# A twelve-stage transformer forward: the shared expert in half precision with its first group ahead of the stage border, and four gate banks in the last dense stage

**Profiler page.** The page is one execution under the profiler, slowest core; times in us unless marked ns, Lnnn a source line. Parts: engine busy times, 40 slices in busy tenths (PEclk is TensorE's granted clock), DMA queues, the critical chain, the costliest instruction groups (busy, mean ns, idle before and its releaser), DMA issues.

```text
span 2204.6 us, 35748 instructions
## 1 busy us (share of the span) xinstructions
PE 1987.3 (90%) x12400; PEld 1331.5 (60%) x12400; DVE 1452.5 (66%) x4611; ACT 1103.5 (50%) x2793; POOL 744.6 (34%) x767
## 2 busy tenths in 40 slices
PE   7888988998999999888899999878888898999889
PEld 4555556776565564565546778556665466666746
DVE  7665546555575557787732876699787775767753
ACT  4333333756433332587711565678687323778322
POOL 3222134100222232235532565566353432011253
PEclk9999999999999999999999999999999999999999
DMA  8999701100100002101142445400140100000100
GB/s 284 334 332 349 258 5 53 59 20 1 63 1 1 1 1 93 40 21 62 48 197 91 141 146 149 163 1 1 60 146 13 39 1 15 2 2 1 42 1 38
DMA packets 40449, 180.55 MB, mean 82 GB/s; under 512 B 6832, under 2 KB 24496, under 8 KB 37136
## 3 DMA queue, kind: packets, MB, share of 16 engines
q1 hardware_dynamic: 32640, 157.17, 20.9%
q0 software_dynamic: 7632, 21.11, 2.7%
HBM read 155.06 MB, written 98.89 MB: 115 GB/s over the span
## 4 chain that ended last, share of the span: by engine, by line
PE 60%; DVE 22%; ACT 9%; issue 4%; POOL 4%; DMA 1%; POOLq 0%; DVEq 0%; another core or an unknown queue 0%; SPq 0%; ACTq 0%
PE ps L248 40%; PE ps L814 4%; ACT BIG L898 3%; PE ps L799 3%; PE ps L2121 3%; DVE BIG L858 3%; ACT BIG L348 2%; PE ps L833 2%; DVE XN L305 2%; PE ps L2133 1%; PE ps L322 1%; PE ps L316 1%; DVE SML L289 1%; PE ps L3603 1%; DVE SML L2947 1%
## 5 line engine op out<-in xcount | busy, mean ns | idle before, releaser
L248 PE MATMUL ps<-BIG 128*128 128x256 f16 (+2 forms) x1616 | 327.5, 352 | 15.0 <-DVE BIG L2749 5.6
L898 ACT ACTIVATE BIG<-BIG,SML 128x256 f32<-128x256 f32 (+1 forms) x768 | 315.2, 482 | 23.3 <-DVE SML L858 23.2
L248 PEld LDWEIGHTS ps<-BIG 128*128 128x128 f16 (+1 forms) x1616 | 216.4, 135 | 106.4 <-issue 64.8
L348 ACT ACTIVATE BIG<-ps 128x512 f32<-128x512 f32 (+1 forms) x336 | 175.7, 560 | 149.4 <-PE ps L814 133.7
L814 PE MATMUL ps<-CST,BIG 128*128 128x128 f32 x1408 | 210.8, 283 | 41.1 <-ACT BIG L898 25.6
L706 POOL TENSOR_TENSOR BIG<-BIG 128x512 f16<-128x512 f32 x120 | 141.6, 1182 | 266.2 <-ACT BIG L640 235.6
L814 PEld LDWEIGHTS ps<-CST,BIG 128*128 128x128 f32 x1408 | 156.2, 143 | 113.5 <-issue 61.2
L248 PE MATMUL ps<-XN,BIG 128*128 128x512 f16 x864 | 195.5, 380 | 10.2 <-ACT BIG L617 6.0
L858 DVE CUSTOM_DVE_ANT_0 BIG<-ps,BIG 128x256 f32<-128x256 f32 x512 | 181.0, 419 | 32.0 <-PE ps L799 31.1
L252 POOL TENSOR_SCALAR SML<-SML 128x4 f32<-128x4 f32 (+1 forms) x92 | 24.4, 266 | 456.6 <-DVE SML L292 187.8
L248 PE MATMUL ps<-WA,XT 128*128 128x256 f32 (+2 forms) x576 | 135.2, 375 | 24.4 <-DVE X L2293 6.4
(11 more groups left out here) (418 smaller groups left out, 3894.2 us busy)
## 6 DMA issues: line engine op xcount, KB each, us to landing
slots<-in_zeros SPq DMA_DIRECT2D x28, 2640.0 KB, 67.1
WA<-slots SPq DMA_DIRECT2D x95, 132.0 KB
BIG<-in_l1e SPq DMA_DIRECT2D x2, 4224.0 KB
BIG<-spread SPq DMA_DIRECT2D x16, 512.0 KB, 6.3
BIG<-in_l0e SPq DMA_DIRECT2D x8, 768.0 KB, 8.4
BIG<-in_ctxT SPq DMA_DIRECT2D x8, 512.0 KB, 6.6
BIG<-in_ctxT SPq DMA_DIRECT2D x16, 256.0 KB, 3.0
BIG<-in_ctx SPq DMA_DIRECT2D x16, 256.0 KB, 3.5
```

The source lines that it names most:

```text
L248: m = T.e.matmul(ps, l, r, start=i == 0, stop=i == len(pairs) - 1)
L348: return q.e.activation(o, i, ACT.Copy) if q is A else q.e.tensor_copy(o, i)
L898: A.e.activation(s[:, q, 0:kn[q]], s[:, q, 0:kn[q]], ACT.Exp, bias=mx[:, q:q + 1], scale=-1.0, accum_out=c["SUM"][b % 2][:, at_sum:at_sum ...
```

**Old kernel.**

| what | value |
|---|---|
| median of three executions (lowest, highest) | 2196.73 us (2196.61, 2201.77) |
| the profiled execution | 2206.42 us |
| its span, first to last instruction | 2204.6 us |
| busy share of the span: PE, DVE, ACT, POOL | 90%, 66%, 50%, 34% |
| mean granted PE clock | 0.981 |
| chain that ended last: PE, DVE, ACT | 60%, 22%, 9% |
| stage 2, 573 to 846 us: PE busy | 267.63 of 273 |
| shared expert of stage 5, 1123 to 1208 us: PE, DVE, ACT, POOL busy | 84.93, 20.82, 11.46, 30.79 of 85 |
| stage 8, 1720 to 1760 us: PE, DVE busy | 33.99, 34.90 of 40 |
| start of stage 11, 2099 to 2140 us: PE, POOL busy | 31.81, 29.30 of 41 |

**Computes.**

```
# stage 5, L1_ffn: 32 experts of 128 columns, 4 per token, and one shared expert of 512 columns
logits = flat @ router_w.T + router_bias            # softmax, top 4, weights over their sum
h = silu(flat @ gate_w[e].T) * (flat @ up_w[e].T)
out = sum over the 4 experts of weight * (h @ down_w[e].T)
out = out + silu(flat @ sgate_w.T) * (flat @ sup_w.T) @ sdown_w.T
# stage 11, L3_ffn: 1,024 columns
return relu(x @ w1 + b1) @ w2 + b2
```

**Change tried.** Stage 5. Group 0 of the shared expert stays float32; its blocks m = 0 and 1 (gate and up) are issued inside stage 4's tail where 24 of 26 warming matmuls stood, and block 2 in `idle(4)` where 4 stood. The shared weights are split into float16 hi and lo meanwhile, and groups 1 to 3 use three float16 products for one float32 product. Their input is split by ACT (`upper_5`) and DVE (`lower_5`), their hidden values by ACT (`hidden_high`) and DVE (`hidden_low`). The exponential for the routing weights moves from ACT's start of the stage to the second block of group 2. SP loads the experts in four pieces: the last two wait, for group 0's down products and for the last gate products, since their places hold data of the shared expert.

Stages 2, 8 and 11. The first blocks of the next stage's first unit are issued ahead of its fence in the places of warming matmuls: blocks 0 and 1 of stages 2 and 8, the gates of blocks 0 to 3 of stage 11. Stage 11 has a ring of four gate banks and takes its groups in the order 2, 1, 0, 3.

```
-    ("ob", 1, 7): 12, ("xn", 5, 3): 26, ("idle", 4): 4, ("xn", 8, 2): 8, ("idle", 7): 13, ("idle", 10): 12
+    ("xn", 5, 3): 2
...
 def idle(p):
+            elif p == 10:
+                b = 7
...
+            if p in (1, 7):
+                begin_ahead(p + 1, 1)
+            if p == 4:
+                begin_ahead(5, 2)
+            if p == 10:
+                for m in range(4):
+                    begin_ahead(11, m)
             warm(b, "idle", p)
...
+        def begin_ahead(p, m):
+            if p == 11:
+                ring = F11["rings"][0]
+                waits(T, *S10["ring"].freed[ring.which[ring.i % 4]])
+                unit_pe(p, F11["it"], F11["order"][0][1], m, *F11["rings"], True)
...
+            waits(T, ("max", before, c["np"] - 1, 3))
+            if p == 5:
+                shared_gates_pe(F5, 0, m, *F5["rings"])
+            else:
+                unit_pe(p, it, g, m, *(F2 if p == 2 else F8)["rings"])
...
 def project_pe(c, b, OB, pairs):
+            if p == 1 and b == B - 1:
+                begin_ahead(2, 0)
 def post_out_pe(c, b, pairs):
+                if p == 4 and b == B - 1:
+                    for m in range(2):
+                        begin_ahead(5, m)
+                if p == 7 and b == B - 3:
+                    begin_ahead(8, 0)
...
 def dense(...):
-                        order=[(0, g) for g in range(NG)], parts=...)
+                        order=[(0, g) for g in groups(p)], parts=...,
+                        rings=[Banks(marks, (0, 1) if bias is None else range(4)), Banks(marks, (2, 3))])
...
 def l1_ffn_sp(c):
-            for lo in range(10, EXPERTS, 11):
-                l1_experts(lo, lo + 11)
+            l1_experts(10, 21)
+            l1_experts(21, 25)
+            waits(SP, ("down", "sh", 0, 1))
+            l1_experts(25, 28)
+            waits(SP, ("gate", "sh", NG - 1, 3), ("upp", "sh", NG - 1, 3))
+            l1_experts(28, EXPERTS)
             waits(SP, ("scat", NT - 1, 3))
...
+        def shared_pairs(c, w, g, m):
+            if g == 0:
+                return [(sx[:, k, tok(m)], XT[:, k, 0:GT]) for k in range(2)]
+            x = c["x16"][:, g - 1, :, :, :]
+            return [z for k in range(2) for z in ((hi[:, w, k, tok(m)], x[:, 0, k, :]), (lo[:, w, k, tok(m)], x[:, 0, k, :]),
+                                                  (hi[:, w, k, tok(m)], x[:, 1, k, :]))]
+        def shared_gates_pe(c, g, m, RG, RU):
+            waits(T, ("w5",), *([("wlo", 5, 0), ("x16", 5, g)] if g else []))
...
+        def shared_down_pe(c, g, RD):
+                waits(T, *([("lo", "sh", g, 3), ("wlo", 5, 1)] if g else [("hid", "sh", 0, 3)]))
...
 def l1_ffn_act(c):
+                    waits(A, ("gate", "sh", g, m), *([("lo", "sh", g if m >= 2 else g - 1, (m - 2) % 4)] if g > 1 or m >= 2 else []))
+                    A.e.activation(c["SB"][m % 2], bank("gate", "sh", g, m), ACT.Silu, scale=c["r"]["bk"][:, 0:1])...
```

More of the change, by code:

```diff
@@ L334, in idle @@
                 b = 0
[L335 to L336 removed]
+            elif p == 10:
+                b = 7
+            elif p in (0, 3):
+                b, before = {0: S0.get("RY"), 3: S3.get("ring")}[p].take(("idle", p))
                 waits(T, *before)
@@ L568, in units_pe @@
                     for m in range(nh):
[L569 to L574, removed]
-                        group(PS[b], it["gate"](m, g)).then_inc(*T.sig("gate", it["tag"], g, m))
-                        if not relu:
-                            b, before = RU.take(("upp", it["tag"], g, m), ("hid", it["tag"], g, m))
-                            waits(T, *before)
-                            group(PS[b], it["up"](m, g)).then_inc(*T.sig("upp", it["tag"], g, m))
+                        if (it["tag"], g, m) not in ahead:
+                            unit_pe(p, it, g, m, RG, RU, relu)
                         if background is not None:
@@ L1168, in post_out_dve @@
                 logits_dve(2, NG - 2)
+            if after(p) == 5 and b == B - 1:
+                next(split_5("dve"))
             if b % 2 and after(p) is not None and not ends_later(after(p), b // 2):
@@ new lines, in shared_gates_pe, with shared_down @@
+        def shared_gates_pe(c, g, m, RG, RU):
+            waits(T, ("w5",), *([("wlo", 5, 0), ("x16", 5, g)] if g else []))
+            for w, ring, name, free in ((0, RG, "gate", "silu"), (1, RU, "upp", "hid")):
+                b, before = ring.take((name, "sh", g, m), (free, "sh", g, m))
+                waits(T, *before)
+                group(PS[b], shared_pairs(c, w, g, m)).then_inc(*T.sig(name, "sh", g, m))
+        def shared_down(c, g, t):
+            if g == 0:
+                sd = W[5]["sd"].rearrange("p (k n) -> p k n", k=4)
+                return [(c["H0"][:, x, tok(t)], sd[:, x, :]) for x in range(4)]
+            h = c["h16"][:, g % 2, :, :, :]
+            return [(h[:, x, m, tok(t)], c["dn16"][y][:, m, :]) for m in range(4) for x, y in ((0, 0), (1, 0), (0, 1))]
@@ L2064, in l1_ffn_pe @@
+        def shared_down_pe(c, g, RD):
+            for h in range(2):
+                b, before = RD.take(("down", "sh", g, h), ("acc", "sh", g, h))
+                waits(T, *before)
+                waits(T, *([("lo", "sh", g, 3), ("wlo", 5, 1)] if g else [("hid", "sh", 0, 3)]))
+                for i in range(2):
+                    m = group(PS[b][:, i * 256:(i + 1) * 256], shared_down(c, g, 2 * h + i))
+                m.then_inc(*T.sig("down", "sh", g, h))
         def l1_ffn_pe(c):
-            w = W[5]
@@ L2077, in l1_ffn_pe @@
                     for m in range(4):
-                        for ring, name, x, free in ((RG, "gate", sg, "silu"), (RU, "upp", su, "hid")):
-                            b, before = ring.take((name, "sh", g, m), (free, "sh", g, m))
-                            waits(T, *before)
-                            group(PS[b], [(x[:, k, tok(m)], XT[:, k, g * GT:(g + 1) * GT]) for k in range(2)]).then_inc(
-                                *T.sig(name, "sh", g, m))
+                        if g == 0 and phases[0] == 5:
+                            next(split, None)
+                        if ("sh", g, m) not in ahead:
+                            shared_gates_pe(c, g, m, RG, RU)
                 if g == 2:
@@ L2451, in add_b2 @@
             waits(G, ("w11",))
-            for g in range(NG):
+            for g in groups(11):
                 waits(G, ("xn", 11, g))
@@ L4088, in _ @@
                     load_decay()
-            for g in range(NG):
+            for g in groups(phases[-1]):
                 if phases[-1] == 11:
```

202 lines of the change are left out of this document (163 added, 39 removed), and 3 rows, old and new, of the table WARM.

**Predicted.** PE was taken to bound the kernel (90% busy, alone on the shared expert's chain). Stages 5, 2, 8 and 11 gave 18.1 + 0.3 + 3.2 + 5.7 = 27.3 us, from 2196.73 to 2169.4 us; range 2162 to 2178.

**After the run.** Change in run time: -1.0%.

| what | before | changed |
|---|---|---|
| median of four executions (lowest, highest) | 2199.25 us (2196.61, 2203.74) | 2177.27 us (2174.28, 2180.70) |
| ratio of the changed kernel to the one before, 95% interval | | 0.9895 (0.9875 to 0.9915) |
| the profiled execution, its span | 2206.42, 2204.6 us | 2180.70, 2178.9 us |

The medians differ by 22.0 us; 27.3 were forecast. The measured time lies in the range, 0.7 us from its end, and 7.9 us above the forecast one; 2.5 of the 7.9 come from the start of the sum, 2196.73 in the forecast where the median of before is now 2199.25. The profiled executions differ by 25.7.

A forecast was written before the change was run, and what follows sets the result against it.

The forecast's parts named there:

- Price of a float16 product: PE: 0.218 us per 512-column product, three replacing one float32 matmul; a group's gates and ups 10.5 us, downs 5.24.
- Ahead of the fence: Stage 5: early float32 blocks fill PE's waits at no cost; DVE's added work delays the fence passage 1.3 us.
- Group 1 and the rest: Stage 5: PE waits 2.7 us for lo parts, 1.7 on a bank, about 1.5 later; downs end at 1188.7.
- The first tile: End of stage 5: first tile starts at 1189.6 after a 0.9 us wait for loads; stage gains 18.1 us.
- rival B: End of stage 5: first tile waits for loads in series, 1193.2 instead of 1189.6, so 2173 us; chance 0.13.
- Stage 2: Stage 2's start: two blocks run ahead, but the last group's turn needs DVE's scaling; gain 0.3 us.
- Stage 8: Stage 8's start: first product ready at POOL's fence, so DVE's first hidden block comes sooner; gain 3.2 us.
- Stage 11: Stage 11: four gates run ahead, first relu 1.56 us earlier, second group's gates 4.9 earlier; gain 5.7 us.
- rival E: Stage 5: PE's clock stays at 1.2 GHz through groups 1 to 3, doubling 47.2 us, so 2216.6; chance 0.03.
- C: Stage 5: DVE and ACT, not PE, set groups 1 to 3; 4 to 6 us more waits, 2174; chance 0.08.
- D: Upper ends of the gains in stages 2, 8 and 11 hold, 7.6 us more, 2161.8; chance 0.09.
- F: Gates issued ahead of fences are late themselves, only float16 pays, 2187 us; chance 0.05.

The follow-up runs named there:

- Slots first: Changed kernel with the first five slot loads right behind the last scatter, then experts 28 to 31, then stage 6's weights; 2174.26 us, ratio 0.9890.
- the version with warming: Changed kernel with 16 warming matmuls between the last down product and the wait for the first tile; 2178.91 us, ratio 0.9907.
- stage 5 alone: Changed kernel with the edits of stages 2, 8 and 11 taken back and their warming matmuls restored; 2184.86 us, ratio 0.9924.
- the unpaced run: Changed kernel with slots loaded first and POOL's 32 scatters no longer waiting for one product each; 2184.62 us, ratio 0.9909.
- dense scatters: Two runs with POOL's scatters not waiting for products and slots loaded first, the second also with two moves on DVE; 2184.62 and 2184.17 us.

**Why the prediction held, point by point.**

- **Price of a float16 product**: right; 10.52 and 5.40 us measured, 10.5 and 5.24 forecast.
- **Ahead of the fence**: DVE's delay of the turn was 0.9 us (it comes 6.9 us behind POOL's addition instead of 6.0), 1.3 forecast. That block 2 costs nothing was wrong in its reason: it ran at the lower clock, 5.72 us for 8 records against 3.68 for block 3's 8, and the ranking came 2.2 us later than the turn's delay explains. It cost little because group 1 waited for DVE in any case: PE's 2.7 us of waiting for the lo part became 0.20.
- **Group 1 and the rest**: on the path the last down product ended at 79.7 us, 80.4 forecast (1188.7 less 1108.27). Both DVE waits were there, with 1.70 and 1.53.
- **The first tile**: the step that was mis-sized. Its wait was put at 0.9 us, with the 427 GB/s row as the nearer one; it was 3.8. The row told of bandwidth, and the wait came from order: a scatter that lands in 6.6 us behind one load, and slots in 6.4 behind another. The bound in series, 1193.2 less 1108.27 = 84.9 on the path, was the better guide (83.5 to 85.0 measured). It is rival B's number; but B adds two loads up, and does not name the scatter's landing that stands between them, so part of the match is luck. A second price, which no row of before could show here, is the clock behind the wait, 1.9 us (1.4 in the second execution). Together they make 18.1 into 13.9, with 0.7 given back by the earlier end of the down products. Slots first and the version with warming take back 3.8 and 3.3 us (of the 3.3 one belongs to block 2's clock), so this cause is shown. Over both executions of each kernel the gain is 11.9 to 13.9.
- **Stage 2**: 0.3 forecast, 0.2 measured, with the named wait for DVE's scaling.
- **Stage 8**: 3.2 forecast, 3.0 to 3.1 measured in every kernel with the edit, 0.0 without.
- **Stage 11**: 5.7 forecast, 4.6 measured (4.4 to 6.1 over all kernels with four banks); as forecast most of it in the second group, and blocks 6 and 7 partly at the lower clock, 4.76 us for 4.7. These blocks took 3.24 to 4.88 us over those kernels, which is most of the spread. The first relu came 0.84 us earlier instead of 1.56, since DVE passed the fence 0.75 us later: ahead of it products in stage 10's tail, behind a wait of 1.94 us in either kernel, ran partly at the lower clock (four took 1.91 us instead of 1.03). All ten traces with the edits of stages 8 and 11 show this, none of the three without; why is open.
- **The clock in groups 1 to 3**: rival E did not come in the profiled execution. The granted clock was 1.00 from 1131 to 1188, and 0.51 behind the 3.81 us of idle. The Trainium skill, TensorE: Matmul & The Clock Gate, section Part 1: The HAM clock gate, says that the throttle is the default and that activity releases it. The trace agrees behind the 3.81 us. Behind shorter waits it went either way. Ahead of the fence, behind waits of 0.80 and 0.72 us, the clock fell to 0.50 in this trace and stayed at 1.00 in the one with warming, where group 1's first products waited 2.43 us and still ran at the full level (timeline of PE):

```profile
1121.61 6.65 PE L247 MATMUL ps<-BIG,XN 128*128 128x512 f16 x30 [2.43 <-DVE XN L464]
```

  But 18 products behind 2.06 or 2.07 us took 5.75 us instead of 4.06 in the second execution of the changed kernel, in stage 5 alone and in the unpaced run. So a part of E came in these, 1.7 us of its 47.2.
- **Rivals C, D, F**: C (DVE sets the groups) took only the two named waits; D's upper ends did not hold; F fell, since the products ahead were there at the fences.
- **The sum**: stages 2, 5, 8 and 11 make 0.2 + 13.9 + 3.0 + 4.6 = 21.7 us, beside 22.0 between the medians (23.0 in the later set on another chip: 2204.12 less 2181.16). The profiled pair's 25.7 holds stage 7's 5.2 by accident and loses 1.8 in stages 9 and 10, at a lower clock (below). That the measured time stayed inside the range, whose end it nearly reached, is in part luck: in the later set the same kernel took 2181.16 us.

**What to carry to other kernels.**

When PE's work in a stage shrinks, list the transfers that start on its last products, in the order in which they are issued, whatever their queue (here the scatters go by POOL's and the loads by SP's), and price the wait as a chain of landings, not as bytes over bandwidth; a load that nobody needs soon belongs behind those that the next step waits for. A wait on PE can cost more than its length, because the work behind it can run at the lower clock: here 3.8 us of waiting cost 1.4 to 1.9 more. Compare stages by the same instruction in two traces, and take a second profile of the kernel before: a single pair can show microseconds that belong to one execution.

**What was not expected of the hardware.**

The same instructions behind the same short waits met different clocks. At the start of stage 9 PE waits 0.62, 1.05 and 0.88 us in both executions of the changed kernel, and the first eight matmuls behind the last of these waits take 1.97 us in the one and 1.13 in the other (timelines of PE, in this order):

```profile
1826.83 1.97 PE L247 MATMUL ps<-WA 128*128 128x128 f32 x8 [0.88 <-DVEq L259]
```

```profile
1824.84 1.13 PE L247 MATMUL ps<-WA 128*128 128x128 f32 x8 [0.88 <-DVEq L259]
```

From the end of stage 7 to stage 11, 1.8 us are lost in the one and 0.0 in the other, so this is one reason why executions of one kernel differ. It is not chance alone: eight of the ten traces with the edits of stages 8 and 11 lose 1.1 to 1.8 us there, and none of the three without. PE's order in that stretch is the same in all, so what the edits have to do with it stays open.

The other surprise is the stop of DVE and ACT under dense scatters, 5.7 and 4.2 us in one run and 18.2 and 20.7 in the other, whose cause stays open.
